# A graph layer's row gather: one tile in sixty moves from GpSimd's indirect transfers to SyncE's single-row transfers

**Trace summary.** The page is one execution under the profiler, slowest core; times in us unless marked ns, Lnnn a source line. Parts: engine busy times, 40 slices in busy tenths (PEclk is TensorE's granted clock), DMA queues, the critical chain, the costliest instruction groups (busy, mean ns, idle before and its releaser), DMA issues.

```text
span 2115.6 us, 33329 instructions
## 1 busy us (share of the span) xinstructions
PE 1705.8 (81%) x7409; PEld 1466.4 (69%) x7409; DVE 1240.9 (59%) x3737; ACT 367.5 (17%) x617; POOL 1579.9 (75%) x1681
## 2 busy tenths in 40 slices
PE   1499999988888878888888888888887878888886
PEld 0378787866677766777767776666776667766676
DVE  6666666655555565555555555555555555555553
ACT  6322222111111111111111111111111111111110
POOL 7777777777777777777777777777777777777774
PEclk9999999988888878888888888888888888888887
DMA  8622222222222222222222222222222222222221
GB/s 221 193 60 61 61 59 63 59 60 60 60 61 58 58 58 61 60 58 59 60 60 60 59 59 60 60 60 60 58 60 60 60 60 59 58 60 61 60 60 35
DMA packets 100575, 140.45 MB, mean 66 GB/s; under 512 B 37327, under 2 KB 72425, under 8 KB 99024
## 3 DMA queue, kind: packets, MB, share of 16 engines
q0 software_dynamic: 53216, 109.04, 20.1%
q1 hardware_dynamic: 47344, 31.25, 5.0%
HBM read 126.54 MB, written 13.68 MB: 66 GB/s over the span
## 4 chain that ended last, share of the span: by engine, by line
POOL 39%; PE 26%; issue 20%; DMA 7%; DVE 4%; DVEq 3%; ACT 1%; POOLq 0%; ACTq 0%
POOL G L418 36%; PE mix L807 13%; PE prod L829 13%; DMA G<-h_table,idx 7%; POOL X_early L397 3%; DVE agg L678 2%; DVE onehot L656 2%; DVEq L668 1%; ACT idx L545 1%; DVEq L678 0%; DVEq L676 0%; POOLq L424 0%; ACTq L545 0%; DMA src_i<-in_src_dram 0%; DVEq L656 0%
## 5 line engine op out<-in xcount | busy, mean ns | idle before, releaser
L418 POOL DMA_INDIRECT G<-h_table,idx x1598 | 1513.0, 947 | 488.8 <-issue 457.8
L829 PE MATMUL prod<-onehot,G 128*128 128x208 f32 x3322 | 1074.8, 413 | 343.7 <-DVE agg L678 170.4
L678 DVE TENSOR_TENSOR agg<-prod,agg 128x208 f32 x1661 | 620.1, 373 | 821.8 <-PE prod L829 755.4
L829 PEld LDWEIGHTS prod<-onehot,G 128*128 128x128 f32 x3322 | 598.3, 224 | 575.8 <-DVE onehot L656 389.3
L807 PEld LDWEIGHTS mix<-W,agg 128*128 128x128 f32 x3552 | 878.7, 312 | 5.4
L807 PE MATMUL mix<-W,agg 128*128 128x128 f32 x3552 | 874.0, 376 | 0.0
L656 DVE TENSOR_SCALAR onehot<-keys_iota,key_t 128x208 f32<-128x208 f32 x1661 | 697.1, 420 | 0.2
L545 ACT ACTIVATE idx<-src_t 128x8 int32 (+1 forms) x220 | 45.7, 208 | 1275.0 <-PE prod L829 1274.9
L527 ACT ACTIVATE agg<-zeros 128x2256 f32<-128x2256 f32 x109 | 226.2, 2075 | 0.0
L522 ACT ACTIVATE out_sb<-mix 128x128 f32<-128x128 f32 x111 | 30.8, 278 | 415.4 <-PE mix L807 415.4
L397 POOL DMA_INDIRECT X_early<-in_x_dram,src_t x63 | 61.6, 977 | 22.3 <-issue 18.9
(11 more groups left out here) (72 smaller groups left out, 99.7 us busy)
## 6 DMA issues: line engine op xcount, KB each, us to landing
G<-h_table,idx POOLq DMA_INDIRECT x1598, 2.5
x_t<-in_x_dram SPq DMA_DIRECT2D x110, 64.0 KB, 1.8
out_dram<-out_sb SPq DMA_DIRECT2D x110, 64.0 KB
xh<-in_x_dram SPq DMA_DIRECT2D x5, 1024.0 KB, 10.8
h_table<-xh SPq DMA_DIRECT2D x5, 1024.0 KB
xh<-in_x_dram SPq DMA_DIRECT2D x1, 1088.0 KB, 20.2
h_table<-xh SPq DMA_DIRECT2D x1, 1088.0 KB
X_early<-in_x_dram,src_t POOLq DMA_INDIRECT x63, 5.8
```

The source lines that it names most:

```text
L418: pool.indirect_dma_start(G[:, j, :], None, h_dram[:, :], bass.IndirectOffsetOnAxis(ap=idx[:, j:j + 1], axis=0)).then_inc(gathered[j], 16)
L678: dve.tensor_tensor(w, prod[j % AHEAD][:, 0:KEYS], w, ALU.add).then_inc(prod_free, 1)
L829: pe.matmul(prod[j % AHEAD][:, 0:KEYS], G[:, j, :], onehot[:, j % AHEAD, :], start=True, stop=True).then_inc(prod_ready, 1)
```

**Old kernel.**

| | before |
|---|---|
| time, median of 2 runs | 2114.43 us |
| profiled execution, time (its span) | 2115.6 us |
| busy: TensorE matmul | 1705.8 us (81%) |
| busy: GpSimd | 1579.9 us (75%) |
| busy: VectorE | 1240.9 us (59%) |
| busy: ScalarE | 367.5 us (17%) |
| gathers from the table | 1598, 947 ns each |
| DMA, mean | 66 GB/s |

**Reference program.**

```python
def reference(x, src, dst, edge_type_16, weight, w_comp, bias):
    h = jnp.maximum(_layernorm(x, axis=-1), 0.0)
    W = jnp.einsum('rb,bio->rio', w_comp, weight)      # 16 x 128 x 128
    y = jnp.einsum('ni,rio->rno', h, W)
    msg = y[edge_type_16, src]                         # 212500 x 128
    return x + jax.ops.segment_sum(msg, dst, num_segments=12500) + bias
```

**Patch.** SyncE fetches the 128 rows of tile 14 of every fourth group, in groups 24, 28, ..., 108 (22 tiles), by 128 transfers of one row of 512 bytes each; the row number is loaded into a register, 16 at a time. The rows go to G_rows, which has two slots. They are fetched while the four groups ahead are worked on: 16 rows behind each x load and 16 behind each output store. GpSimd leaves these 22 tiles out, and TensorE waits for a semaphore that counts the rows. To this end the loops of SyncE and TensorE now cover 8 groups in one turn (before 2), and GpSimd's covers 4 (before 1). The buffer out_sb shares its space with wt, which is used only at the start, so that G_rows has room.

```diff
@@ -48,7 +48,11 @@
     assert FULL % 2 == 0 and EARLY_GROUPS % 2 == 1 and EARLY % EARLY_CH == 0
 
 
-    RUNS = ((1, EARLY_GROUPS - 1, True), (EARLY_GROUPS, FULL - 1 - EARLY_GROUPS, False))
+    SPAN_GROUPS = 4
+    ROW_TILE = TG - 1
+    ROW_SETS = (FULL - 1 - EARLY_GROUPS) // (2 * SPAN_GROUPS)
+    ROW_END = EARLY_GROUPS + 2 * SPAN_GROUPS * ROW_SETS
+    ROW_BATCH = 16
     MIX_FROM = 2
     MIX_EACH = 2
     AHEAD = 3
@@ -122,19 +126,21 @@
         keys_iota = sb("keys_iota", [P, SPAN, R + 1])
         zeros = sb("zeros", [P, R])
 
-        wt = sb("wt", [Q * B, D, DQ])
+        w_space = sb("w_space", [P, D, DQ])
+        wt = w_space[0:Q * B, :, :]
+        out_sb = w_space[:, 0:2 * D // DQ, :].rearrange("p (t a) b -> p t (a b)", t=2)
         wc_q = sb("wc_q", [Q * B, Q, R])
         W = sb("W", [P, R, D])
         bias_bc = sb("bias_bc", [P, D])
 
         idx = sb("idx", [P, TG], I32)
         G = sb("G", [P, TG, D])
+        G_rows = sb("G_rows", [P, 2, D])
         X_early = sb("X_early", [P, EARLY, D])
         onehot = sb("onehot", [P, AHEAD, KEYS])
         agg = sb("agg", [P, 2, WIN, R])
         x_t = sb("x_t", [P, 2, D])
         x_last = sb("x_last", [P, D])
-        out_sb = sb("out_sb", [P, 2, D])
 
         excess = sb("excess", [P, 5])
         excess_max = sb("excess_max", [P, 1])
@@ -209,6 +215,7 @@
         early_placed = sem("early_placed")
         gathered = [sem(f"gathered{j}") for j in range(TG)]
         onehot_ready = sem("onehot_ready")
+        rows_fetched = [sem("rows_fetched0"), sem("rows_fetched1")]
         prod_ready = sem("prod_ready")
         prod_free = sem("prod_free")
         agg_zeroed = sem("agg_zeroed")
@@ -333,18 +340,45 @@
                 sp.dma_start(dstn, srcn).then_inc(h_stored, 16)
             edge_loads(sp, dst, nxt_i, nxt_in, skip=1)
             sp.wait_ge(rows_in, 32)
-            with sp.Fori(0, FULL // 2) as gg:
+            sp.wait_ge(h_stored, 16 * TABLE_CH)
+
+            def fetch_rows(t, slot, first_row):
+
+                for a in range(first_row, first_row + P // (2 * SPAN_GROUPS), ROW_BATCH):
+                    _, nodes = nc.values_load_multi_w_load_instructions(
+                        src[bass.ds(t * P + a, ROW_BATCH)].rearrange("(o e) -> o e", o=1), engines=[sp.engine],
+                        min_val=0, max_val=N - 1,
+                        skip_runtime_bounds_check_because="the row's DMA checks its address against the table's end")
+                    for i in range(ROW_BATCH):
+                        sp.dma_start(G_rows[a + i:a + i + 1, slot, :], h_dram[bass.ds(nodes[i], 1), :]
+                                     ).then_inc(rows_fetched[slot], 16)
+
+            def rows_of_group(g, par, fetch=None):
+
+                base = sp.value_load(base_row[0:1, bass.ds(g, 1)], min_val=0, max_val=N - P)
+                sp.dma_start(x_t[:, par, :], x[bass.ds(base, P), :]).then_inc(xt_in[par], 16)
+                if fetch is not None:
+                    t, slot, half = fetch
+                    fetch_rows(t, slot, half * P // (2 * SPAN_GROUPS))
+                sp.wait_ge(out_ready, g + 1)
+                sp.dma_start(out[bass.ds(base, P), :], out_sb[:, par, :]).then_inc(out_stored, 16)
+                if fetch is not None:
+                    fetch_rows(t, slot, (half + 1) * P // (2 * SPAN_GROUPS))
+                sp.wait_ge(out_stored, (g + 1) * 16)
+                sp.sem_inc(out_free, 1)
+
+            first = EARLY_GROUPS - 1
+            with sp.Fori(0, first // 2) as gg:
                 for par in range(2):
-                    g = gg * 2 + par
-                    base = sp.value_load(base_row[0:1, bass.ds(g, 1)], min_val=0, max_val=N - P)
-
-
-                    sp.dma_start(x_t[:, par, :], x[bass.ds(base, P), :]).then_inc(xt_in[par], 16)
-                    sp.wait_ge(out_ready, g + 1)
-                    sp.dma_start(out[bass.ds(base, P), :], out_sb[:, par, :]).then_inc(out_stored, 16)
-
-                    sp.wait_ge(out_stored, (g + 1) * 16)
-                    sp.sem_inc(out_free, 1)
+                    rows_of_group(gg * 2 + par, par)
+            with sp.Fori(0, ROW_SETS) as i:
+                for m in range(2 * SPAN_GROUPS):
+                    g = i * (2 * SPAN_GROUPS) + (first + m)
+                    slot, quarter = divmod(m, SPAN_GROUPS)
+                    used = i * (2 * SPAN_GROUPS) + (first + (slot + 1) * SPAN_GROUPS)
+                    rows_of_group(g, (first + m) % 2, (used * TG + ROW_TILE, slot, 2 * quarter))
+            for g in range(ROW_END - 1, FULL):
+                rows_of_group(g, g % 2)
 
             with general_path(sp):
 
@@ -406,7 +440,7 @@
 
             pool.wait_ge(h_stored, 16 * TABLE_CH)
 
-            def gathers(g, tiles):
+            def gathers(g, tiles, rows=False):
                 for j in range(tiles):
 
                     if j == 0:
@@ -415,13 +449,18 @@
                     if j == IDX_A:
                         pool.wait_ge(idx_ready[1], g + 1)
                         pool.sem_inc(idx_seen, 1)
+                    if rows and j == ROW_TILE:
+                        continue
                     pool.indirect_dma_start(G[:, j, :], None, h_dram[:, :],
                                             bass.IndirectOffsetOnAxis(ap=idx[:, j:j + 1], axis=0)
                                             ).then_inc(gathered[j], 16)
 
             with pool.Fori(0, EARLY_GROUPS) as g:
                 gathers(g, TABLE_TILES)
-            with pool.Fori(EARLY_GROUPS, FULL) as g:
+            with pool.Fori(0, 2 * ROW_SETS) as i:
+                for m in range(SPAN_GROUPS):
+                    gathers(i * SPAN_GROUPS + (EARLY_GROUPS + m), TG, m == SPAN_GROUPS - 1)
+            for g in range(ROW_END, FULL):
                 gathers(g, TG)
             gathers(FULL, LAST_TILES)
 
@@ -549,7 +588,7 @@
                         renew(g - 1, 1 - par)
 
             step(0, 0, True, first=True)
-            for start, groups, early in RUNS:
+            for start, groups, early in ((1, EARLY_GROUPS - 1, True), (EARLY_GROUPS, FULL - 1 - EARLY_GROUPS, False)):
                 with act.Fori(0, groups // 2) as gg:
                     for i in range(2):
                         step(gg * 2 + (start + i), (start + i) % 2, early)
@@ -811,14 +850,21 @@
 
                 return [lambda term=term: part(term) for term in terms]
 
-            def products(g, tiles, early, parts=()):
+            def products(g, tiles, early, parts=(), rows=None, row_tile_at=None):
 
 
                 parts = list(parts)
                 for j in range(tiles):
                     t = g * TG + j
 
-                    if j < TABLE_TILES:
+                    left = G[:, j, :]
+                    if rows is not None and j == ROW_TILE:
+                        slot, fetched = rows
+                        pe.wait_ge(rows_fetched[slot], fetched * 16 * P)
+                        left = G_rows[:, slot, :]
+                    elif j == ROW_TILE and not early:
+                        pe.wait_ge(gathered[j], row_tile_at * 16)
+                    elif j < TABLE_TILES:
                         pe.wait_ge(gathered[j], (g + 1) * 16)
                     elif not early:
                         pe.wait_ge(gathered[j], (g + (1 - EARLY_GROUPS)) * 16)
@@ -826,7 +872,7 @@
                         pe.wait_ge(early_placed, g + 1)
                     pe.wait_ge(onehot_ready, t + 1)
                     pe.wait_ge(prod_free, t + 1)
-                    pe.matmul(prod[j % AHEAD][:, 0:KEYS], G[:, j, :], onehot[:, j % AHEAD, :],
+                    pe.matmul(prod[j % AHEAD][:, 0:KEYS], left, onehot[:, j % AHEAD, :],
                               start=True, stop=True).then_inc(prod_ready, 1)
                     if j >= MIX_FROM:
                         for part in parts[:MIX_EACH]:
@@ -839,12 +885,19 @@
 
             products(0, TG, True)
             pe.wait_ge(w_ready, W_BANKS)
-            for start, groups, early in RUNS:
-                with pe.Fori(0, groups // 2) as gg:
-                    for i in range(2):
-                        g = gg * 2 + (start + i)
-                        products(g, TG, early, mix_full(g - 1, (start + i - 1) % 2))
-            products(FULL - 1, TG, False, mix_full(FULL - 2, 0))
+            with pe.Fori(0, (EARLY_GROUPS - 1) // 2) as gg:
+                for i in range(1, 3):
+                    g = gg * 2 + i
+                    products(g, TG, True, mix_full(g - 1, (i - 1) % 2))
+            with pe.Fori(0, ROW_SETS) as i:
+                for m in range(2 * SPAN_GROUPS):
+                    g = i * (2 * SPAN_GROUPS) + (EARLY_GROUPS + m)
+                    slot, quarter = divmod(m, SPAN_GROUPS)
+                    products(g, TG, False, mix_full(g - 1, (EARLY_GROUPS + m - 1) % 2),
+                             (slot, i + 1) if quarter == SPAN_GROUPS - 1 else None,
+                             i * (2 * SPAN_GROUPS - 2) + (m + 1 - slot))
+            for g in range(ROW_END, FULL):
```

(1 more changed line is left out.)

**Forecast.** The prediction took GpSimd's gathers to bound the kernel from group 21 on: 2114.4 - 27.5 for 22 gathers + 2 for loop turns and contention = 2089 us, expected between 2083 and 2150.

**Effect.** New time over old: 1.1713, so slower.

| | before | after |
|---|---|---|
| time, median of 2 runs | 2114.43 us | 2477.76 us (2473.93 to 2481.59) |
| ratio to before, 95% interval | | 1.1713 [1.1686, 1.1740] |
| profiled execution (span) | 2115.6 us | 2472.1 us |
| gathers by GpSimd, mean of one | 1598, 947 ns | 1576, 944 ns |

The change made the kernel 363 us slower. These are lines of the page of the changed kernel: busy time, the chain that ended last by engine and by line, the costliest groups that changed, and the DMA issues.

A forecast was written before the change was run, and what follows sets the result against it.

The forecast's parts named there:

- GpSimd sets the pace: GpSimd from group 21: never waits, 18.8 us a group; 22 gathers fewer at 1.252 us save 27.5 us, 1.3%.
- SyncE has room: SyncE's queue: 32 row issues at 0.3 us take 9.6 us, beside some 3 us, and fit into 18.8 us.
- the register work: SyncE's row issues: included in the estimated 0.3 us for each row, against 0.34 us with register address, 0.21 us plain.
- The last 16 rows come some 4 us late: Tile 14, once in four groups: rows landed by 1014, TensorE waits some 4 us, which should stay hidden.
- The slack of TensorE: TensorE: some 3 us to spare in a group, about 12 us in four groups, to hide the late rows.
- 2 us for loop turns and contention: Whole kernel: 2 us in all added to the forecast time for loop turns and contention.
- The way to the other side: SyncE's queue: at 0.6 us a row, 22.2 us a group, 300 us more, about 2390 us; slower by over 2%: 0.22.

**Why the prediction was wrong.**

The main cause of the slowdown: SyncE's queue works in order, and with the row fetches in it a group takes it 22.0 us, where GpSimd's gathers take 18.8. The x loads and output stores of every group stand in the same queue, so the whole kernel was slowed to SyncE's pace. With the fetches kept but used by nobody, and GpSimd still gathering everything, the kernel took 2433.3 us against 2115.0. With the fetches issued one group earlier and the queue's time cut under 18.8 us, it took 2086.4 us (half of the rows left out) and 2090.2 us (all rows, their numbers read from SBUF instead of HBM).

Step by step:

- **GpSimd sets the pace, and 22 gathers of 1.252 us fewer are worth 27.5 us.** Right. With the gathers left out and no fetches at all the kernel took 2089.5 us, 25.7 us less than before.
- **SyncE has room: 32 rows at 0.3 us and 3 us for store and x load are 12.6 us.** This is the step that failed. The row, an estimate from the 0.21 us of a plain one-row transfer and the 0.34 us of a 128-row one, took 0.41 us: 0.23 us for the transfer instruction, two small ones for its register address, and some 0.12 us between them. That is 3.6 us in a group. Larger was what the sum gave no term, unless it was meant by "the register work" in the 0.3 us: the row numbers have to get into registers, and the 16-number load took 3.4 us, 2.9 of it two loads one behind the other, of the tensor's address and of the numbers in HBM. There are two in a group: 6.8 us. What is left of the 3 us was 2.0, as the wait for the store's landing passes under the rows. In all 13.2 + 6.8 + 2.0 = 22.0 us. With the loads counted in, a row cost 20.0 / 32 = 0.63 us.
- **The last 16 rows come some 4 us late once in four groups, and that stays hidden.** Wrong, and a second cause. The last of these rows was issued about 10 us behind the store, not 5, as the number load stands ahead of the 16 rows, and TensorE waited 17.3 us for it. With all fetches one group earlier the kernel took 2433.9 us instead of 2477.8, so 44 us hung on it. It is a net figure: a late group took some 3.3 us more than the others, 22 times, but with the rows in time the turns of SyncE's loop cost their 30 us. The slack of TensorE was counted over four groups, but the lateness closes a ring: store, 16 rows, tile 14, 13.4 us of tiles and mixing, next store. With the row numbers read from SBUF but the rows as late as before, one turn of this ring took 23.7 us, and that kernel, at 2181.8 us, still lost 3.1%.
- **2 us for loop turns and contention.** Contention was none that shows: gathers took 944 ns and landed in 2.5 us, as before. But a turn of SyncE's loop, now eight groups long, cost 2.7 us beyond the rest, 11 times, 30 us in all when SyncE sets the pace and no late row hides it.
- **The way to the other side, 0.6 us for a row and about 2390 us.** This was the right mechanism: 22.2 us for a group were forecast there and 22.0 were measured, and its 0.6 us for a row with its register work were 0.63. It had a chance of 0.22 and lay outside the range, though the trace of before held a price for part of what was missing. VectorE loads 16 numbers from SBUF into registers once in a group there, and its queue shows 1.1 us for each.

That load, in the kernel before, by its line (duration ns min/median/max):

```profile
L668 DVEq TENSOR_LOAD <-offs_row x111: 1096/1100/1364, 93.9 to 2080.5; - x111
```

With two loads of 1.1 us, 0.34 us for a row (the slower of the two transfers that the estimate went by) and the 3 us, the sum would have been 16.1 us, only 2.7 us under GpSimd's pace. A read from HBM that takes twice as long as one from SBUF would have used most of that. A chance of 0.76 for "it fits" did not follow from such a margin. The Trainium skill, in Runtime: NRT & Kernel Launch, section Instruction fetch mechanics, gives about 200 ns for each register loaded from HBM. By that figure 16 would take an estimated 3.2 us. The runs showed 1.86 us, which is below it, and 1.05 us for the address ahead of it.

Where the 363 us went, from these runs: 293 us the queue's length, 30 us its loop turns, 44 us the late rows beyond those turns, which makes 367. The 26 us that the lighter GpSimd offers are in none of them, as SyncE, not GpSimd, set the pace.

**What to carry to other kernels.**

An engine's queue that looks empty still has a budget: the pace of the loop minus everything that stands in it, and every register load, address instruction and gap between them counts, as do the loads and stores of other stages that wait their turn behind it. Sum it instruction by instruction before work is moved there, and look where the numbers for registers are read from: from SBUF one load of 16 took 1.07 us, from HBM the load and the one for the tensor's address took 2.9 us. Slack summed over several rounds does not hide a late transfer whose arrival gates the very store that lets the next transfers be issued; issue such transfers a round earlier.

**What the runs showed of the hardware.**

- A one-row transfer of 512 bytes with a register address held SyncE's instruction queue for 228 ns and came every 0.41 us, in all kernels, whether 8 or 16 stood in a row (3.14 us for 8). A 128-row transfer took 0.36 us.
- 2,816 such transfers did not lengthen the gathers (944 to 947 ns, landing 2.5 us in every kernel where the page gives it).
- The turn of the long loop with the rows in it left a gap of 2.4 us in SyncE's queue (2.7 us in the kernel with the fetches one group earlier and the numbers from HBM). These are pieces of the chain of waits of the kernel with SBUF numbers and earlier fetches, with start us, us and what:

```profile
990.91 2.41 issue
...
993.43 0.45 SPq L367
```

The instruction queues moved 0.88 and 0.15 MB in the changed kernel where they had moved 0.08 and 0.08 before. This fits with what the Trainium skill says in Runtime: NRT & Kernel Launch, section Instruction fetch mechanics, that a taken branch to code outside the window at hand has to fetch it first. One packet of an instruction queue falls into the gap shown. With no row fetches in SyncE's loop, still one turn for 8 groups, the gap is not there: at ten turns the x load came 2.4 to 3.0 us behind the end of the store's issue, at the other groups 2.1 to 2.7 us, and the instruction queues moved 0.10 and 0.15 MB. So the turn alone does not make the gap; it comes with the rows in the body, and with half of the rows it is there as well (the x load then waits 4.0 us at a turn, where 1.2 us are usual). That it is the fetch of instructions itself is argued, not shown.
